# Two layers of attention and experts: weight splits on other engines, one division for a tile, a value fold in pieces

**Profile.** How to read it: one execution, slowest core, us unless ns; L and a number is a source line. 1 busy time by engine, 2 the same in 40 slices (tenths; PEclk the granted TensorE clock), 3 DMA queues, 4 the chain that set the end, 5 groups by cost and what they waited for, 6 DMA issues and landing times.

```text
span 88.4 us, 2395 instructions; the slowest of 8 cores (86.6 to 88.4 us)
## 1 busy us (share of the span) xinstructions
PE 79.7 (90%) x652; PEld 59.6 (67%) x652; DVE 59.0 (67%) x178; ACT 50.6 (57%) x108; POOL 54.9 (62%) x64
## 2 busy tenths in 40 slices
PE   2989996789697999999999799997999999999980
PEld 1268883641485888788789367933868877778950
DVE  2077759985766579989916568855658869975510
ACT  0614934585479899600038465797778595855400
POOL 6031555995999999599003017049999686799910
PEclk9999999999999999999999999999999999999999
DMA  0799999999997100099089100000000000000001
GB/s 0 198 265 212 333 315 250 345 337 336 339 347 293 67 0 0 0 301 359 4 250 357 46 0 0 7 0 0 0 0 4 7 4 0 0 0 7 0 0 59
DMA packets 3102, 11.14 MB, mean 126 GB/s; under 512 B 489, under 2 KB 1042, under 8 KB 2578
## 3 DMA queue, kind: packets, MB, share of 16 engines
q1 hardware_dynamic: 2944, 10.84, 37.6%
q10 hardware_dynamic: 146, 0.16, 1.0%
HBM read 10.86 MB, written 0.13 MB: 124 GB/s over the span
## 4 chain that ended last, share of the span: by engine, by line
PE 69%; DVE 9%; issue 9%; DMA 4%; POOL 3%; ACT 2%; DVEq 0%; ACTq 0%; POOLq 0%
PE acc_ps L587 10%; PE up_ps L560 6%; PE up_ps L562 5%; PE up_ps L561 5%; DMA keys_sb<-keys 4%; PE gate_ps L532 3%; PE acc_ps L595 3%; PE acc_ps L597 2%; PE acc_ps L596 2%; PE gate_ps L533 2%; PE gate_ps L536 2%; PE acc_ps L399 2%; POOL rstd_f L1271 2%; PE m_ps L574 2%; PE m_ps L428 2%
## 5 line engine op out<-in xcount | busy, mean ns | idle before, releaser
L330 POOL TENSOR_TENSOR w_raw<-w_raw,weight_scale 128x512 f32<-128x512 f32 (+1 forms) x13 | 15.0, 1156 | 0.9 <-ACT w1hi L757 0.9
L1319 POOL TENSOR_TENSOR hid_lo<-wkv_sb,hid_hi 128x512 f16<-128x512 f32 x10 | 12.0, 1226 | 2.3 <-ACT hid_hi L819 2.3
L1150 DVE SCALAR_TENSOR_TENSOR wkv_sb<-up_ps,silu 128x512 f32<-128x512 f32 (+1 forms) x12 | 7.9, 664 | 3.4 <-PE up_ps L562 3.1
L587 PE MATMUL acc_ps<-wkv_sb,w_raw 128*128 128x256 f32 x38 | 9.4, 384 | 0.0
L399 PE MATMUL acc_ps<-zeros 128*128 128x512 f16 (+1 forms) x29 | 9.3, 446 | 0.0
L819 ACT ACTIVATE hid_hi<-wkv_sb 128x512 f16<-128x512 f32 x10 | 6.3, 627 | 5.0 <-DVE wkv_sb L1150 5.0
L337 POOL TENSOR_TENSOR w0lo<-w_raw,w0hi 128x512 f16<-128x512 f32 (+1 forms) x7 | 8.6, 1225 | 0.9
L337 POOL TENSOR_TENSOR w1lo<-w_raw,w1hi 128x640 f16<-128x640 f32 (+1 forms) x6 | 8.2, 1361 | 0.9
L757 ACT ACTIVATE w1hi<-w_raw 128x512 f16<-128x512 f32 (+1 forms) x15 | 8.7, 646 | 0.0
L587 PEld LDWEIGHTS acc_ps<-wkv_sb,w_raw 128*128 128x128 f32 x38 | 6.7, 190 | 1.1 <-issue 0.3
L318 DVE SCALAR_TENSOR_TENSOR w1lo<-w_raw,w1hi 128x512 f16<-128x512 f32 x9 | 7.1, 802 | 0.2 <-issue 0.2
(11 more groups left out here) (288 smaller groups left out, 222.1 us busy)
## 6 DMA issues: line engine op xcount, KB each, us to landing
w_raw<-w_gate SPq DMA_DIRECT2D x1, 1408.0 KB, 18.7
w_raw<-w_up SPq DMA_DIRECT2D x1, 1408.0 KB, 8.4
w_raw<-w_down SPq DMA_DIRECT2D x1, 1408.0 KB, 7.0
wkv_sb<-wkv SPq DMA_DIRECT2D x1, 1024.0 KB, 10.0
w_raw<-w_gate SPq DMA_DIRECT2D x3, 256.0 KB, 5.8
w_raw<-w_up SPq DMA_DIRECT2D x1, 576.0 KB, 11.7
w_raw<-w_down SPq DMA_DIRECT2D x1, 576.0 KB, 14.4
w_raw<-w_up SPq DMA_DIRECT2D x2, 256.0 KB, 11.3
```

The lines of the kernel that those rows point to most:

```text
L330: engine.tensor_tensor(raw[:, cols], raw[:, cols], weight_scale[:, :].broadcast_to((P, cols.stop - cols.start)), ALU.mult).then_inc(scaled, 1)
L587: mm = pe.matmul(acc_ps[:, 0:TOK], WEIGHTS[layer][0][2][:, s * P:(s + 1) * P], hid[:, n % RING, i * TOK:(i + 1) * TOK], start=(s == 0), st ...
L1150: done = dve.scalar_tensor_tensor(hid[:, r, 0:w], factor, COMB * (SW if n in FLOAT_STEPS else 1.0), silu[:, step_of(n)[1], 0:w], op0=ALU.m ...
L1319: pool.tensor_tensor(hid_lo[:, n % RING, :], hid[:, n % RING, :], hid_hi[:, n % RING, :], ALU.subtract).then_inc(lo_done, 1)
```

**Starting point.**

- time, median of 3 runs: 89.52 us (89.5 to 90.1)
- profiled execution: 89.96 us, its slowest core's span 88.4 us
- TensorE matmul busy: 79.7 us (90%)
- VectorE / ScalarE / GpSimd busy: 59.0 / 50.6 / 54.9 us (67 / 57 / 62%)
- chain that ended last: PE 69%, DVE 9%, issue 9%, DMA 4%, POOL 3%, ACT 2%
- granted TensorE clock: 1.00 on six cores, 0.981 on two

**Computes.**

```python
x = x + xattn0(_layernorm(x), ctx, ctx, mask)   # 16 heads of 8, softmax over 32 keys, then out_w
x = x + ffn0(_layernorm(x))                     # 32 experts of 64, 6 picked, and a shared expert
x = x + xattn1(_layernorm(x), ctx)              # 16 heads of 64, scores clipped at +-11, softmax, Wo
x = x + ffn1(_layernorm(x))                     # 4 open experts of 704, 2 picked
...
        o = jax.nn.silu(g) * u @ dn.T           # each expert: gate, up and down product
```

**Change tried.** In the first attention both units of a tile lie in neighbouring banks, so that one product serves a tile, and the second tile has one reciprocal. The low part of gate chunk 2 of the first layer goes from VectorE to GpSimd, behind the root; the scaling of gate chunk 0 goes from GpSimd to ScalarE. The high part of up chunk 3 is converted behind the fifth silu and not behind the second. In the second attention the low part of up chunk 0 of the last part goes from VectorE to GpSimd, behind the root; the value fold is done in three pieces, two of them ahead of the scores, in another bank, and the warm-up matmuls there are left out. Three warm-up matmuls are added in the first attention.

```diff
-        LO_ENGINE = [["PPDP", "PPPP", ""], ["DDDPP", "DDDPP", "PPDDD"]]
+        LO_ENGINE = [["PPPP", "PPPP", ""], ["DDDPP", "PDDPP", "PPDDD"]]
...
-        value_bank = (up_ps[:, 0, 0:P], m_ps[:, 1, 0:P], up_ps[:, 1, 0:P], m_ps[:, 0, 0:P])
+        value_bank = (up_ps[:, 0, 0:P], up_ps[:, 1, 0:P], m_ps[:, 0, 0:P], m_ps[:, 1, 0:P])
+        tile_values, tile_sums = ([banks[:, 0:2, a:a + 64] for banks in (up_ps, m_ps)] for a in (0, 64))
...
             spread_keys(1)
+            warm(1, acc_ps[:, 0:TOK])
...
-            warm(3)
+            warm(5)
...
-                pe.wait_ge(o_t_done, 2 * t + 2)
+                pe.wait_ge(o_t_done, t + 1)
...
             mm.then_inc(fold_k_mm, 1)
-            warm(2)
+            def values_fold(pairs):
+                for k in pairs:
+                    rows, c = slice(64 * (k % 2), 64 * (k % 2) + 64), k // 2
+                    mm = pe.matmul(acc_ps[rows, c * P:(c + 1) * P], v1_pair[:, k, :, :].rearrange("p h j -> p (h j)"), wo1[:, k, :],
+                                   start=True, stop=(k > 0))
+                return mm
...
+            values_fold((0, 1))
             turn_rows("l1", lat_bank)
-            warm(1)
+            pe.matmul(acc_ps[0:2 * KEYS, 0:P], ones_row[:, P - KEYS:P + KEYS], rows_sb[:, P:2 * P], start=False, stop=True)
+            values_fold((2, 3))
...
-            for k in range(8):
-                rows, c = slice(64 * (k % 2), 64 * (k % 2) + 64), k // 2
-                mm = pe.matmul(up_ps[rows, 0, c * P:(c + 1) * P], v1_pair[:, k, :, :].rearrange("p h j -> p (h j)"), wo1[:, k, :],
-                               start=True, stop=(k > 0))
...
+            values_fold(range(4, 8)).then_inc(fold_v_mm, 1)
...
             rows_before(0)
+            rows_before(1)
             turn1(0)
             turn1(1)
-            rows_before(1)
+            values1(0)
             turn1(2)
-            values1(0)
             turn1(3)
...
             exponentials(0)
+            first_cols = chunk_cols(0, 0, 0)
+            act.wait_ge(whi_done[0][0], 1)
+            act.activation(w0_raw[0][:, first_cols], w0_raw[0][:, first_cols], ACT.Copy, scale=SW).then_inc(scaled_act, 1)
...
-            after_silu = {0: [(0, 1, 2)], 1: [(0, 1, 3)]}
+            after_silu = {0: [(0, 1, 2)], 4: [(0, 1, 3)]}
...
-            inverse_sums(0)
+            inverse_sums(0, slice(0, 1))
             turn_probs(3)
-            inverse_sums(1)
+            inverse_sums(0, slice(1, 2))
             attended(0)
+            inverse_sums(1, slice(0, 2))
             attended(1)
-            inverse_sums(2)
-            inverse_sums(3)
-            attended(2)
-            attended(3)
...
-            rows_and_norm("f0", out_mm, xa_bank, lambda: split_low(dve, 0, 0, 2, wlo_dve))
+            rows_and_norm("f0", out_mm, xa_bank, lambda: None)
...
-            split_low(dve, 1, 1, 0, wlo_dve)
             split_low(dve, 1, 1, 1, wlo_dve)
...
-            split_low(pool, 0, 0, 0, wlo_pool)
-            scale_weights(pool, 0, 0, 1)
+            pool.wait_ge(scaled_act, 1)
+            less_high(pool, 0, 0, 0, wlo_pool)
+            split_low(pool, 0, 0, 1, wlo_pool)
             inverse_sigma("f0")
-            less_high(pool, 0, 0, 1, wlo_pool)
+            split_low(pool, 0, 0, 2, wlo_pool)
...
             inverse_sigma("l1")
+            split_low(pool, 1, 1, 0, wlo_pool)
```

More of the change, by code:

```diff
@@ L249, in build_program @@
         whi_done = [[sem(f"whi{y}_{k}") for k in range(3)] for y in (0, 1)]
-        LO_ENGINE = [["PPDP", "PPPP", ""], ["DDDPP", "DDDPP", "PPDDD"]]
+        LO_ENGINE = [["PPPP", "PPPP", ""], ["DDDPP", "PDDPP", "PPDDD"]]
         wlo_dve, wlo_pool = ([[sem(f"wlo_{e}{y}_{k}") if e in LO_ENGINE[y][k] else None for k in range(3)] for y in (0, 1)] for e in "DP")
-        scaled = sem("scaled")
+        scaled, scaled_act = sem("scaled"), sem("scaled_act")
         ghi_done, glo_done = sem("ghi_done"), sem("glo_done")
@@ L335, in less_high @@
             cols = chunk_cols(layer, which, c)
-            engine.wait_ge(scaled, scaled_count[0])
+            if scaled_count[0]:
+                engine.wait_ge(scaled, scaled_count[0])
             engine.tensor_tensor(lo[:, which, cols], raw[which][:, cols], hi[:, which, cols], ALU.subtract).then_inc(done[layer][which], 1)
@@ L662, in _ @@
             mm.then_inc(fold_k_mm, 1)
-            warm(2)
+            def values_fold(pairs):
[4 more added lines that the diff above has]
+                return mm
+            pe.wait_ge(y_done, TILES)
+            pe.wait_ge(kv_done, 4)
+            pe.wait_ge(ld_wo1, 16)
+            values_fold((0, 1))
             turn_rows("l1", lat_bank)
-            warm(1)
+            pe.matmul(acc_ps[0:2 * KEYS, 0:P], ones_row[:, P - KEYS:P + KEYS], rows_sb[:, P:2 * P], start=False, stop=True)
+            values_fold((2, 3))
             pe.wait_ge(fold_k_done, 1)
@@ L670, in _ @@
                           start=True, stop=True).then_inc(score1_mm, 1)
-            pe.wait_ge(kv_done, 4)
-            pe.wait_ge(ld_wo1, 16)
-            for k in range(8):
-                rows, c = slice(64 * (k % 2), 64 * (k % 2) + 64), k // 2
-                mm = pe.matmul(up_ps[rows, 0, c * P:(c + 1) * P], v1_pair[:, k, :, :].rearrange("p h j -> p (h j)"), wo1[:, k, :],
-                               start=True, stop=(k > 0))
-                if k == 0:
-                    pe.matmul(up_ps[0:2 * KEYS, 0, 0:P], ones_row[:, P - KEYS:P + KEYS], rows_sb[:, P:2 * P], start=False, stop=True)
-            mm.then_inc(fold_v_mm, 1)
+            values_fold(range(4, 8)).then_inc(fold_v_mm, 1)
             def values1(u):
@@ L701, in rows_before @@
                     pe.wait_ge(exp1_done, 3)
-                else:
-                    pe.wait_ge(fold_v_done, 1)
                 pe.matmul(x2_bank[t], ident, x1[:, t, :], start=True, stop=False)
             rows_before(0)
+            rows_before(1)
             turn1(0)
             turn1(1)
-            rows_before(1)
+            values1(0)
             turn1(2)
-            values1(0)
             turn1(3)
@@ L865, in _ @@
                 act.activation(probs1[:, u // 2, unit_cols(u)], score1_bank[u], ACT.Exp, scale=SCALE1).then_inc(exp1_done, 1)
-                if u == UNITS - 1:
-                    act.wait_ge(fold_v_mm, 1)
-                    act.activation(fold_v[:, :, :], up_ps[:, 0, :].rearrange("p (c d) -> p c d", c=4), ACT.Copy).then_inc(fold_v_done, 1)
+            act.wait_ge(fold_v_mm, 1)
+            act.activation(fold_v[:, :, :], acc_ps[:, :].rearrange("p (c d) -> p c d", c=4), ACT.Copy).then_inc(fold_v_done, 1)
             for u in range(UNITS):
@@ L1000, in turn_probs, with inverse_sums, attended @@
                 dve.transpose(probs_t[:, u // 2, unit_cols(u)], probs[:, u // 2, unit_cols(u)]).then_inc(turn_done, 1)
[L1002 to L1009, removed]
+            def inverse_sums(t, halves):
+                dve.wait_ge(value_mm, 2 * t + halves.stop)
+                dve.reciprocal(den_inv[:, t, 64 * halves.start:64 * halves.stop].rearrange("p (h n) -> p h n", n=64),
+                               tile_sums[t][:, halves, :]).then_inc(den_done, halves.stop - halves.start)
+            def attended(t):
+                dve.wait_ge(den_done, 2 * t + 2)
+                dve.tensor_tensor(o_t[:, t, :].rearrange("p (h n) -> p h n", h=2), tile_values[t],
+                                  den_inv[:, t, :].rearrange("p (h n) -> p h n", h=2), ALU.mult).then_inc(o_t_done, 1)
             turn_probs(0)
```

**Predicted.** TensorE carries most of the chain of waits, so what counts is whether its next matmuls start sooner. 89.52 + 0.2 (first up product later) - 0.4 (second attention) = 89.3 us, range 88.4 to 90.0.

**Outcome.** Change in run time: +3.1%.

| | before | after |
|---|---|---|
| time, median of 4 runs | 89.63 us (89.5 to 90.1) | 92.44 us (92.26 to 92.67) |
| ratio | | 1.0306, 95% interval 1.0259 to 1.0352 |
| profiled execution, span of its slowest core | 89.96, 88.4 | 92.36, 90.8 |
| cores with mean clock 0.981 | 2 of 8 | 4 of 8 |
| chain that ended last | PE 69%, DVE 9%, POOL 3% | PE 55%, DVE 14%, POOL 11% |

A forecast was written before the change was run, and what follows sets the result against it.

The forecast's parts named there:

- no difference beyond 1% as the likeliest case: Whole kernel: time within 1% of before, chance 0.57; faster by over 1% 0.28, slower by over 1% 0.15.
- The root of the layer norm would be 0.37 us shorter: First attention to first up product: root without gate chunk 2's split beside it takes 0.69 us instead of 1.06.
- The gate steps would lose their wait for a silu: First layer's gate products: the 0.50 us wait goes, as up chunk 3's conversion comes behind the fifth silu.
- The joined division would save 0.1: First attention: joined division saves some 0.1 us more, so the root ends near 21.46 instead of 21.95.
- The low part of up chunk 0 would come late and hold the first up product: First up product: GpSimd's extra operation, about 1.15 us, makes the low part 28.78, the product near 28.85, 0.2 later.
- TensorE was there 1 us earlier, as foretold: First up product: TensorE reaches it about 1 us sooner, near 27.7 instead of 28.66, then waits for GpSimd.
- The second attention would give 0.4 back: Second attention: most of the value fold leaves between scores and turns; last turned-probability copy about 0.4 us sooner.
- ScalarE would limit the gain: Behind the second attention: ScalarE's table load and conversions limit the gain to about 0.4, though the sum may be 0.6 sooner.
- the 0.1 to 0.2 granted to them: Second attention: the two folds ahead of the scores may eat 0.1 or 0.2 us of the gain.
- The strongest way to the other side, 89.9 us,: Added warm-up ahead of queries and folds ahead of scores each delay their stage 0.2, GpSimd later still: 89.9 us.

**Why the prediction was wrong.**

The forecast was 89.3 us, with no difference beyond 1% as the likeliest case, and the kernel takes 92.44, 3.1% over before. The main cause is two parts of the change that cost about 1.1 to 1.2 us each, and the slowest core had both. One is the weight split that went to GpSimd. It stands on GpSimd's queue ahead of the low part that the first up product needs, and that product came 0.81 us later; from the first output product to the last matmul three of the five cores of the changed kernel whose clock stayed full took 69.2 to 69.3 us (the other two 68.7), cores with that split alone put back on VectorE 68.1, and cores of the kernel before 67.7. The other is the warm-up matmuls, on zeros, that were left out of the second attention: without them TensorE's clock fell from full speed to 0.50, 1.2 GHz, on three of the eight cores of the profiled execution while the scores ran, which took 1.17 us on the slowest, and the slowest core sets the time.

Whole kernels with one part undone were timed where most cores were granted 0.81 of full speed. There the changed kernel took 1.0 to 1.4 us more than the kernel before, with two warm-ups put back 0.7 to 0.8 more, and with the split alone put back 0.1 to 0.2 less. The last figure holds some of the second cause too: mean clocks that point to a fall stand in 7 of 23 executions with the split back and in 3 of 4 of the changed kernel, and why is open.

- *The root of the layer norm would be 0.37 us shorter without a split on VectorE beside it.* Right: 1.06 became 0.71, and 1.06 again with the split back. The Trainium skill says in GPSIMD Engine Reference, section 1, that GpSimd shares its SBUF interfaces with VectorE and contends with some of its instructions; the two durations agree.
- *The gate steps would lose their wait for a silu.* Right: 4.16 became 3.49 us from the first gate product to the sixth step.
- *The joined division would save 0.1.* Wrong, by little: from the first turn (transposition) of probabilities to the second output product 4.14 us before, 4.26 after. One reciprocal of 128x128 took 0.95, and the two of 128x64 that it replaced took 0.95 as well, from the start of one to the end of the other.
- *The low part of up chunk 0 would come late and hold the first up product, 0.2 later than before.* The mechanism was right, the size was not: from first output product to up product 11.36 us against 10.55, so 0.81 later. From the end of the root to the end of that low part took 7.68 us, not 7.32; nearly all of the difference is a longer idle stretch ahead of the last operation (0.47 where such pairs stand about 0.13 apart). The root itself ended only 0.3 earlier, counted from the first output product, not 0.49. TensorE was there 1 us earlier, as foretold, and waited 1.60.
- *The second attention would give 0.4 back, as most of the value fold would leave the place between scores and turns, and ScalarE would limit the gain.* Here the forecast failed in sign. On a core with full clock the stages from the sum behind the first layer to the turn of the rows for the last part took 14.17 us against 13.98. The pieces of the fold ahead of the scores delay the first score by 0.28, more than the 0.1 to 0.2 granted to them. Half of the fold, 8 of 16 passes, stayed behind the scores; that place shrank from 1.74 to 0.59 us, but TensorE then waited 0.61 for probabilities that GpSimd normalizes, and the last ones come from VectorE at the same distance from the first score as before (4.75 against 4.73). So the last values come only 0.09 sooner behind the first score. ScalarE was not the limit: ahead of the next high rows it waited 0.22 for TensorE.
- *The left-out step: the clock.* The sum had no term for the warm-ups that the change leaves out. With them out, the stage from the first score to the last values took 7.40 us instead of 6.23 on cores whose clock fell. Two warm-ups put back in the idle time ahead of the turns kept every clock up there (none of 16 cores fell) and cost no stage anything at full clock. Taking the warm-ups out of the kernel before made the clock fall too (three of eight cores), so neither the folds nor the wait for the up product is needed for it.
- *The strongest way to the other side, 89.9 us,* named a later GpSimd and a delay of 0.2 by the folds ahead of the scores, and both came; it had neither the size of the first nor the clock.

A smaller part: on five of the eight cores, the slowest among them, the low parts of the last part's weighted rows took VectorE about 2.6 us in two operations where the other three took 0.42 to 0.43 and 0.92, and the up product behind them came 0.43 later than before. That the meeting with GpSimd's splits does it was only argued. No kernel with one part undone was timed with all cores at full clock; the division of the 2.8 us rests on the stages of single cores, read from their timelines. With both parts undone, cores at full clock still took about 0.46 us more than before over these stages, so smaller costs of the other edits stay, the delay of the first score and the low rows of the last part among them. One execution of the changed kernel with no core's mean clock below 0.997 took 91.6 us, 0.7 to 1.1 less than the four of its first timing, somewhat less than the 1.17 by the stages.

**What to carry to other kernels.**

When work moves to another engine's queue, add up that queue up to the next result that somebody waits for, with its gaps, and look whether the consumer is being made earlier by the same change: here two gains of 0.3 and 0.7 us became a wait of 1.6. Matmuls on zeros in idle time were not idle work to be traded for useful but thinner matmuls: with the fold's pieces in their place the clock fell on 7 of 16 cores. Look at the granted clock of every core, not of one, and at the slowest, before and after they go. The same stretch of the same program kept its clock on some cores and lost it on others, so the kernel pays by its unluckiest core. And a run with one part undone can change another cost with it: compare the cores that did not fall before a difference is put down to one part.

**What the runs showed of the hardware.**

In the experiments most cores were granted 0.81 of full speed from about the first up product on, neither 1.2 nor 2.4 GHz. Core 0 of the changed kernel there, with the granted clock third from the right, ahead of the DMA share and GB/s:

```profile
50.00:52.00 2.00, 2.00 (x17) 1.92 (x18) 1.32 (x8) 1.29 (x3) 1.00 (x2) 0.81 0.03 11
```

The Trainium skill names such a level, 13/16, in TensorE: Matmul & The Clock Gate, Part 1, and says that it takes a whole die; the level agrees, but in one execution with the split back cores 4 and 5 had a mean clock of 1.000 while 6 and 7 of the same die had 0.866 and 0.848, so by this trace it goes by pairs of cores. The changed kernel was slower than before at both levels, but not by as much: 2.8 us at full clock and 1.0 to 1.4 at this one.

GpSimd's idle stretch of 0.47 us stood ahead of up chunk 0's low part, the sixth operation behind the root, on every core of the changed kernel. With gate chunk 2's pair of operations taken out of the queue it stood ahead of up chunk 1's low part (0.47 to 0.49), which is the sixth then. So in these two kernels it goes by the position behind the root and not by the chunk. Its cause was not tried.
